# Layer-1 attention: the two halves of the key sums are added on POOL, and TensorE multiplies by ones once per group

## The diff under test

POOL adds the two partial sums of a slot into one after the second of them, and signals it on a new semaphore; the job `SUM` waits for that one and multiplies only the combined sums by ones, 4 instead of 8 multiplications a group.

```diff
+        ps_sum = sem("ps_sum")
...
                     pool.wait_ge(exp_done, 2 * (n + 2))
                     pool.tensor_tensor(PS[:, s % 3, c], PT[:, n % RING], PT[:, n % RING + 1], ALU.add)\
                         .then_inc(ps_done, 1)
+                    if c == 1:
+                        pool.wait_ge(ps_done, 2 * s + 2)
+                        pool.tensor_tensor(PS[:, s % 3, 0], PS[:, s % 3, 0], PS[:, s % 3, 1], ALU.add)\
+                            .then_inc(ps_sum, 1)
...
                     elif name[0:3] == "SUM":
                         n = 4 * b + int(name[3])
-                        pe.wait_ge(ps_done, 2 * (2 * n + 2))
-                        for c in range(2):
-                            for j in range(4):
-                                i = pe.matmul(AX1[32 * j:32 * j + 32, :], ones[:, :], PS[:, (2 * n + j // 2) % 3, c, j % 2, :],
-                                              start=(c == 0), stop=(c == 1))
+                        pe.wait_ge(ps_sum, 2 * n + 2)
+                        for j in range(4):
+                            i = pe.matmul(AX1[32 * j:32 * j + 32, :], ones[:, :], PS[:, (2 * n + j // 2) % 3, 0, j % 2, :],
+                                          start=True, stop=True)
```

## The program it belongs to

```python
cp = leaky_relu(einsum('btd,cd->btc', representations, Wc) + bc)
q, k, v = ...                                        # (8, 512, 16, 8), the same, (8, 512, 16, 64)
scores = einsum('bqhd,bkhd->bhqk', q, k) / SCALE
attn = softmax(scores, axis=-1)                      # divides by the sum of the exponentials over the 512 keys
out = einsum('bhqk,bkhd->bqhd', attn, v).reshape(B, T, V_DIM)
proj = leaky_relu(einsum('btv,dv->btd', out, Wo) + bo)
return representations + proj
```

## Where the time went without the edit

| | |
|---|---|
| time, median of 3 | 1787.09 us (1780.89 to 1789.41) |
| the profiled execution: its time, its span | 1784.97 us, 1782.9 us |
| busy over the span: PE, DVE, ACT, POOL | 75%, 52%, 44%, 45% |
| POOL L775 `A_prob_sums<-A_probs`, 128 times | 303.0 us, mean 2367 ns |
| POOL L783 `A_ctxT<-A_ctxT,A_recip`, 64 times | 93.3 us, mean 1459 ns; idle before it 46.5 us, for the DMA of `A_recip` |
| PE L1079 `A_aux<-A_prob_sums,A_ones` | first start 781.8 us, last start 1424.5 us |

### One profiled run, no edit

One profiled execution on the slowest core, in us unless ns is written; L12 is line 12 of the kernel. 1 busy time (PEld: TensorE's weight loads), 2 busy tenths in 40 slices (PEclk: granted clock), 3 DMA queues, 4 the chain that ended last, 5 costly groups with the idle time before them and its releaser, 6 DMA issues. The chain is left out here.

```text
span 1782.9 us, 24615 instructions
## 1 busy us (share of the span) xinstructions
PE 1336.1 (75%) x8250; PEld 602.9 (34%) x8250; DVE 927.1 (52%) x1537; ACT 787.3 (44%) x1491; POOL 808.1 (45%) x854
## 2 busy tenths in 40 slices
PE   3588888988706951499999999999999950059891
PEld 1233433433505840122222222222222240058881
DVE  4466666665321225476867676767766233012223
ACT  1266666667202421166565656565656510024330
POOL 3133333333054430057676656576666704744441
PEclk9999989999557985599999999999999955579996
DMA  2332222230033742122221212121210103137665
GB/s 69 78 89 81 85 86 76 64 84 21 1 113 110 203 123 61 29 67 57 48 61 44 69 39 67 47 61 44 64 41 26 38 13 107 51 89 202 192 194 153
DMA packets 143405, 140.32 MB, mean 79 GB/s; under 512 B 23074, under 2 KB 117730, under 8 KB 140227
## 3 DMA queue, kind: packets, MB, share of 16 engines
q1 hardware_dynamic: 123522, 118.01, 24.9%
q0 software_dynamic: 7104, 14.66, 2.4%
q10 hardware_dynamic: 12672, 6.29, 1.3%
HBM read 97.65 MB, written 40.47 MB: 77 GB/s over the span
## 5 line engine op out<-in xcount | busy, mean ns | idle before, releaser
L834 DVE TENSOR_REDUCE A_neg_max<-A_work 128x2 f32<-128x1024 f32 x256 | 309.9, 1218 | 173.5 <-PE A_work L1016 173.0
L775 POOL TENSOR_TENSOR A_prob_sums<-A_probs 128x1024 f32<-128x1024 f32 x128 | 303.0, 2367 | 174.8 <-ACT A_probs L930 174.4
L930 ACT ACTIVATE A_probs<-A_scores 128x512 f32<-128x512 f32 x512 | 277.7, 596 | 177.7 <-PE A_scores L1005 173.9
L1030 PE MATMUL A_o<-A_probs,A_v 128*64 128x512 f32 x1024 | 279.3, 625 | 1.9 <-ACT A_ctxT L937 1.9
L1537 ACT ACTIVATE F_hT<-F_hp,F_w 128x256 f32<-128x256 f32 x252 | 105.5, 471 | 298.7 <-PE F_hp L1505 297.5
L332 ACT ACTIVATE A_probs<-A_scores 128x512 f32<-128x512 f32 (+1 forms) x384 | 179.6, 521 | 93.1 <-PE A_scores L403 93.0
L1597 POOL DMA_INDIRECT results<-F_ys,F_xs x126 | 121.6, 965 | 161.6 <-DVE F_ys L1560 141.0
L1494 PE MATMUL F_tp<-identf,F_xs 128*128 128x128 f32 x126 | 27.2, 302 | 170.9 <-DMA F_xs<-x_slots 170.6
L1016 PE MATMUL A_work<-k_stack,q_stack 48*128 48x512 bf16 x512 | 105.0, 395 | 44.4 <-DMA k_stack<-qk_scratch 32.1
L257 DVE TENSOR_REDUCE A_neg_max<-A_work 128x8 f32<-128x1024 f32 x64 | 78.4, 1225 | 113.8 <-PE A_work L421 112.6
L1505 PE MATMUL F_hp<-F_xsT,F_w 128*128 128x256 f32 x504 | 124.2, 391 | 0.0
(11 more groups left out here) (209 smaller groups left out, 2042.9 us busy)
## 6 DMA issues: line engine op xcount, KB each, us to landing
A_recip<-A_recips SPq DMA_DIRECT2D x64, 256.0 KB, 3.9
F_w<-in_L_ffn_w SPq DMA_DIRECT2D x63, 258.0 KB
F_w<-in_L_ffn_w SPq DMA_DIRECT2D x63, 256.0 KB
qk_scratch<-A_qk_parts SPq DMA_DIRECT2D x64, 192.0 KB, 3.2
x_slots<-zero SPq DMA_DIRECT2D x16, 520.0 KB, 3.6
F_xs<-x_slots SPq DMA_DIRECT2D x63, 130.0 KB
q_stack<-qk_scratch SPq DMA_DIRECT2D x32, 192.0 KB
k_stack<-qk_scratch SPq DMA_DIRECT2D x32, 192.0 KB
```

The lines of the kernel that those rows point to most:

```text
L775: pool.tensor_tensor(PS[:, s % 3, c], PT[:, n % RING], PT[:, n % RING + 1], ALU.add)\
L834: dve.tensor_reduce(M[:, g % 2, v, 2 * i:2 * i + 2], WORK[:, m % 2], AX.X, ALU.max, negate=True).then_inc(w_free, 1)
L930: act.activation(PT[:, n % RING, half, :], S[:, half, :], ACT.Exp, scale=scale).then_inc(exp_done, 1)
L1030: i = pe.matmul(O[DV * half:DV * half + DV, :], V[:, kt, at:at + DV], PT[:, n % RING, half, :], start=(kt == 0), stop=(kt == TT - 1))
```

## Expected

TensorE was taken as the limit in the layer-1 attention (96.89 of 100 us busy). Additions on POOL's path against TensorE's savings made each batch 0.7 to 2.0 us longer, 6 to 16 us for eight: 1797 us, range 1775 to 1814.

## Timing with the edit

The kernel now needs 1.8% more time.

The kernel after takes 1812.12 us (median of 4 executions, 1808.46 to 1817.62) against 1783.99 us before in the same comparison: a ratio of 1.0179, 95% interval 1.0138 to 1.0221, or 28 us more. The profiled execution has a span of 1815.6 us. 8.2 us of its distance to the profiled span of before lie ahead of the attention's first scores (765.72 us from the start, 757.51 before), where the two programs do the same. The profiled execution of after is the longest of its four.

The account below looks back on a forecast made before the run.

Parts of the forecast that it names:

- 0.86 us off TensorE for each of the 32 groups: Layer-1 attention: dropping half of each group's 8 multiplications by ones saves TensorE about 0.86 us, 3.4 us a batch.
- the 27.5 us: TensorE's saving over all 32 groups in the layer-1 attention; alone, it would give 1760 us.
- a middle batch would get 0.7 to 2.0 us longer: Any batch of the attention: net loss of 0.7 to 2.0 us, or 6 to 16 us for eight.
- the sum: Per batch: 2.4 us for the addition, up to 1.3 us for later reciprocals, less 1.7 us from two groups.
- The projection's step: Fourth pair of heads: the addition before the last normalising delays TensorE about 2.4 us, up to 1.3 us more with late reciprocals.
- POOL would split the next batch's keys later: Each batch: only 1.08 us of POOL idle time lay ahead, so split and spill come about 1.3 us later.
- multiply the loss of a middle batch by eight: Whole attention: 0.7 to 2.0 us for each of eight batches, 6 to 16 us in all.
- POOL's idle time as free: Layer-1 attention: POOL stays under 90% busy, and most of the 18.8 us of additions a batch fills idle time.

## Afterwards

### Why the kernel became slower, and where the prediction failed

The change made the kernel slower by 28 us (1812.12 against 1783.99 us, ratio 1.0179); 1797 us was predicted, with a range up to 1814. The main cause is the new addition on POOL, 64 times 2.48 us, and first of all that it holds up VectorE while it reads (15 to 25 us). Against TensorE's half of the change alone (ratio 0.9892) it costs 51 us, and it works in three ways. They were taken out one after another with a filler, a POOL instruction of 2.31 us that only writes, in place of the addition, and with another place in POOL's queue. By ratios to the kernel before, and by the length from first to last scores in one profiled execution each:

```
                                              addition          filler that only writes
order of the change                         1.0179  688.2 us     1.0095  669.5 us
behind the next normalising                 1.0136  679.9 us     0.9994  656.7 us
TensorE's half of the change alone, POOL as before: 0.9892, 636.2 us; before: 661.1 us
```

- **It holds up VectorE, the largest part of what order and filler take away.** With the filler at the addition's place the kernel was 0.8% faster (15 us), and in the other order 1.4% (25 us). VectorE's in-place leaky step on the values, two inputs from SBUF, took 807 ns before, 1602 ns after, and 1086 ns with the filler; it was 2.22 us long when it met an addition and 0.68 us inside a filler. TensorE's wait for VectorE's copies of the sums rose from 3.8 to 18.9 us and was 4.4 us with the filler. The Trainium skill, SBUF — State Buffer, section Who interferes with whom, says that a VectorE instruction with two SBUF inputs contends with a GpSimd instruction that reads SBUF, not with one that only writes it; these traces agree for this instruction. The layer norm was held up by the filler too (2.34 us for two instructions that take 0.59 us with POOL idle), so the filler takes out only a part of what VectorE loses to POOL.
- **It stands in POOL's queue ahead of a normalising for which TensorE already waits.** The step of TensorE that projects the normalised context grew by 3.95 us a batch (batches 1 to 6), and behind the longest waits TensorE ran at the lower clock (two multiplications in 1.98 instead of 1.08 us). With the addition moved behind the normalising that step was 3.5 us shorter, but the kernel only 0.4% (8 us) faster, which the intervals do not tell from nothing: TensorE then met VectorE's lateness a few steps on. With the reading gone as well, the same move was worth 1.0% (18 us).
- **It takes POOL's time.** With neither the order nor the reading, the kernel was still 1.0% (18 us) slower than with TensorE's half alone. In the last batch, where TensorE makes no maxima and its slots are short, it waits 3.96 us for a single sum in the kernel after and 3.70 us for a filler.

The shares depend on the order in which they are taken out, since one wait hides another.

Point by point, against the prediction:

- **The prediction took 0.86 us off TensorE for each of the 32 groups of multiplications by ones**, and that was right: the four steps of a batch with such multiplications fell by 0.81 to 0.86 us. As time of the kernel, the 27.5 us that it made of them are above what was measured. TensorE's half of the change alone gave 19 us by the medians (13 to 25 us by the interval) and 24.9 us in its trace. A part was waited away again in front of the projection and of VectorE's copies, and another wait, for VectorE's maxima, vanished.
- **It said that a middle batch would get 0.7 to 2.0 us longer.** The mean of the six is 2.0 us, but single ones lie between 2.3 us shorter and 5.2 us longer, and the terms are not those of the sum, so the agreement is in part luck. The projection's step grew by 3.95 us where 2.4 to 3.7 had been said, two steps that wait for VectorE's copies by 0.69 and 1.76 us, for which the sum had nothing, and a wait of 2.2 us for VectorE, which the kernel before had in the fifth slot of three batches, was gone (step shorter by 1.82 us in the mean).
- **It said that POOL would split the next batch's keys later, and that the spill and the reciprocals behind it would be up to 1.3 us late.** This held in two of six batches. Before, the split ended 2.1 us ahead of each batch's border, and the first normalising that waits for reciprocals started 31.0 us behind the border in the mean. After, in four batches the split ended 3.5 us ahead and that normalising started at 29.7 to 30.9 us. In the other two it ended 0.9 and 1.6 us ahead, that normalising started at 32.1 and 33.1 us, and the batches were 3.0 and 5.2 us longer than before. The mean start stayed, at 30.9 us.
- **The step that failed** is to multiply the loss of a middle batch by eight, with no term for VectorE. The first batch, in which nothing is normalised yet, lost 10.7 us: POOL's additions held up VectorE's layer norm (two instructions in 4.08 us beside POOL), and TensorE waited for VectorE's maxima, up to 2.79 us. With the filler, the layer norm there was held up for a shorter time, TensorE's longest wait for a maximum was 0.8 us, and that batch was 1.9 us shorter than before. The last batch and what follows lost 5.3 us. Together that is 16 us in place of the 1.4 to 4 us that the sum had for two batches, which is most of the distance between 10 us and 28 us.
- **The signs were in the profile of before**: VectorE's leaky step had a mean of 807 ns and a shortest of 674 ns, and its layer norm took 3.71 us for two instructions beside POOL's work and 0.59 us without it:

```profile
860.54 0.59 DVE L821 TENSOR_SCALAR A_xn<-x,mean_var,rstd 128x128 f32<-128x128 f32 x2
...
1127.19 3.71 DVE L821 TENSOR_SCALAR A_xn<-x,mean_var,rstd 128x128 f32<-128x128 f32 x2
1127.25 1.27 POOL L783 TENSOR_TENSOR A_ctxT<-A_ctxT,A_recip 128x512 f32<-128x512 f32 x1 [6.27 <-DMA A_recip<-A_recips]
1128.48 2.35 POOL L775 TENSOR_TENSOR A_prob_sums<-A_probs 128x1024 f32<-128x1024 f32 x1
```

The prediction read POOL's idle time as free. It was the time in which VectorE's instructions ran at their shortest: the 26 leaky steps of the kernel before that met no instruction of POOL took 674 to 682 ns each.

Not settled: the first comparison and the later ones have medians of before that differ by 4 us, so shares of a few microseconds are no firmer than that. A filler is 0.17 us shorter than an addition, 11 us over all 64, so a part of the 15 and 25 us can be POOL's time and not the reading. That the first batch's loss is VectorE's hold-up, and where reading and waiting meet in each single step, was read from traces and not varied; one batch of the same program differed by 2.8 us between two executions. Why the wait in the fifth slot vanished stays open.

### What to carry to other kernels

Idle time of POOL is not free when TensorE waits for VectorE here and there: before giving POOL an addition, look for VectorE instructions with SBUF inputs whose mean lies above their shortest, and count what they would lose if POOL ran beside them all the time. Work added to an in-order queue is to be placed behind the instruction that the limiting engine already waits for, and a prediction by batches has to treat the first and the last batch by themselves. When two waits of one engine stand close together, take out both before judging either: here the move alone gave 0.4%, within the uncertainty, and 1.0% with the other cause gone.

### What the runs showed of the hardware

- A POOL instruction of 2.31 us that only writes SBUF left VectorE's two-input instruction at 0.68 us; one of 2.35 us that reads two operands made it 2.22 us long. The same writing instruction did hold up VectorE's layer norm, which has one tensor and two scalars a partition as inputs: two such instructions, issued 0.11 and 0.37 us into it, took 2.34 us together and ended behind it. VectorE's reductions from PSUM stayed at 1218 ns before and 1217 ns after.
- It goes the other way too. In the kernel with the filler, a POOL addition that started 0.05 us after a two-input VectorE instruction of 1.22 us took 3.38 us instead of 2.36. The new additions had a mean of 2481 ns and a shortest of 2337 ns.
- VectorE got its turn between two of POOL's additions that followed each other 0.07 us apart, one instruction at a time: of two layer-norm instructions, the first ended 0.08 us after the first addition and the second 0.08 us after the second, 4.54 us together, and 0.59 us with POOL idle.
- After a wait of 3.71 us TensorE came back at the lower clock (2.07 us for a multiplication that had taken 1.13 us); over the 18 us around it the granted clock was 0.81:

```profile
1143.00:1161.00 18.00, 14.29 (x50) 3.33 (x48) 12.32 (x13) 6.06 (x11) 10.58 (x6) 0.81 0.23 60
```
